# A third gating quarter moved to GpSimd inside the solve, with one eps step, the bias on TensorE and own banks for the last linears

## The diff under test

- GpSimd takes gating quarters 0, 1 and 2 (PC = 3); quarter 2 stands inside the solve, behind its first of three steps. ScalarE copies the up half of quarter 2 too. VectorE keeps quarter 3, in slot 39.
- The norms' two eps steps, one for the root mean squares and one for the layer norms, become one; factors in the squares' scale, in the weights and in the copy of the head sums make up for the common eps. The norm has 12 slots for 13.
- In the loop the bias is added to the linear by a second TensorE product with the identity, and GpSimd's addition goes.
- At the end the linears of segments 13 and 14 have banks of their own, which the norms read directly; w and bias of segment 15 are added by TensorE.

```diff
-NORM_SLOTS = (1, 2, 3, 4, 5, 7, 9, 10, 12, 13, 14, 15, 16)
+NORM_SLOTS = (1, 2, 3, 4, 5, 7, 9, 10, 12, 13, 14, 15)
-GATED_SLOTS = (36, 39)
+GATED_SLOTS = (39,)
-    PC = 2
+    PC = 3
+    BIAS_FROM = NSEG - 4
+    RMS_FACTOR = (LN_EPS / RMS_EPS) ** 0.5 / D
-        last_banks = (ps_h, ps_x)
+        last_banks = (ps_x, ps_z)
...
-            return ["rms"] * (lo < COL_Z) + ["ln"] * (hi > COL_Z) + ["seed"] \
-                + [*RSQRT_STEPS] + ["mean"] * (hi > COL_Z)
+            return ["eps", "seed", *RSQRT_STEPS] + ["mean"] * (hi > COL_Z)
...
         def solve(eng, tt, n, par, between=lambda: None):
...
                 tt(wc[:, :, j + 1:C], wc[:, :, j + 1:C], tmp, ALU.subtract).then_inc(solve_ok, 1)
+                if j == 0:
+                    between()
...
-            def add_w1b(n, h_done):
-                pe.wait_ge(w1b_ok, n + 1)
+            def add_w_and_bias(n, h_done):
+                pe.wait_ge(w1_ok, n + 1)
                 wait(pe, h_ok, h_done)
                 wait(pe, r_ok, n)
-                add(ps_h, w1b[n % 2], True)
+                add(ps_h, w1[n % 2], True)
+                mm(tok_h, ident[:], bias_b[:].unsqueeze(1).broadcast_to([P, J, D]), start=False, stop=False)
...
# TensorE, last_segments
                 down_alone(c)
+                add_w1b_apart(b, ps_h)
                 transpose_y(d)
...
-                linear_alone(b, d + 1)
+                linear_apart(b, ps_h)
                 transpose_xq_apart(c)
-                linear_alone(c, d + 1)
-                last_add_w1b(d)
+                add_w1b_apart(c, ps_p)
+                linear_apart(c, ps_p)
+                last_add_w_and_bias(d)
                 last_transpose_xq(d, 0)
+                last_linear(0)
                 last_transpose_xq(d, 1)
-                last_linear(0)
                 last_linear(1)
...
# GpSimd, body
                     quantise(s - 4)
-                if has(-4):
-                    add_bias(s - 4)
...
-                    solve(pool, tt, s + 1, 1 - par)
+                    solve(pool, tt, s + 1, 1 - par, lambda: gated(s - 2, 2) if has(-2) else None)
+                elif has(-2):
+                    gated(s - 2, 2)
...
# VectorE, last_segments
-                gated(c, 2)
                 gated(c, 3)
...
-                add_r(b)
-                moments("r13", r[b % 2], r_ok, b + 1)
+                moments("r13", tok_h, lin_ok, b + 1)
                 last_quantise(d, 0)
                 last_quantise(d, 1)
-                add_r(c)
-                moments("r14", r[c % 2], r_ok, c + 1)
+                moments("r14", tok_p, lin_ok, c + 1)
```

More of the change, by code:

```diff
@@ L191, in build @@
         newton = scan_bank[:, newton_at:newton_at + COLS]
-        last_banks = (ps_h, ps_x)
+        last_banks = (ps_x, ps_z)
+        tok_p = ps_p[:].rearrange("p (j d) -> p j d", j=J)
         outer_q = outer_bank[:, 0:TOK // 2].bitcast(BF16)
@@ L337, in prepare, with solve @@
                    kc[:, :, j:j + 1].broadcast_to([P, NCH, C - 1 - j, SL, DK]), ALU.mult).then_inc(pprod_ok, 1)
-        def solve(eng, tt, n, par):
+        def solve(eng, tt, n, par, between=lambda: None):
             wc = wu_rows[par][:].rearrange("p (c i) s e -> p c i s e", i=C)
@@ L553, in linear_alone, with add_w1b_apart, linear_apart @@
                 last.then_inc(lin_ok, 1)
+            def add_w1b_apart(n, bank):
+                pe.wait_ge(w1b_ok, n + 1 - BIAS_FROM)
+                if bank is ps_h:
+                    wait(pe, ssh_ok, NSEG)
+                    wait(pe, h_ok, NSEG)
+                    wait(pe, r_ok, n)
+                else:
+                    wait(pe, act_ok, (NSEG - 1) * VC + FC)
+                add(bank, w1b[n % 2], True)
+            def linear_apart(n, bank):
+                pe.wait_ge(xqT_ok, n + 1)
+                for j in range(J):
+                    for i, w in enumerate(w8part):
+                        last = mm(bank[:, j * P:(j + 1) * P], xqT[:, j * P:(j + 1) * P], w[:],
+                                  start=False, stop=(j == J - 1 and i == 2))
+                last.then_inc(lin_ok, 1)
             def down_alone(n):
@@ L577, in last_transpose_xq, with last_add_w_and_bias @@
                 last.then_inc(last_xqtr_ok, 1)
-            def last_add_w1b(n):
-                pe.wait_ge(w1b_ok, n + 1)
-                wait(pe, r_ok, n)
+            def last_add_w_and_bias(n):
                 wait(pe, silu_ok, n * FC + FC)
                 for half in range(2):
-                    mm(half_of(last_banks[half], half), ident[:], half_of(w1b[n % 2][:].rearrange("p j d -> p (j d)"), half),
-                       start=True, stop=False)
+                    pe.wait_ge(last_w_ok, half + 1)
+                    bank = half_of(last_banks[half], half)
+                    mm(bank, ident[:], half_of(w1[n % 2][:].rearrange("p j d -> p (j d)"), half), start=True, stop=False)
+                    mm(bank.rearrange("p (j d) -> p j d", d=D), ident[:],
+                       bias_b[:].unsqueeze(1).broadcast_to([P, J // 2, D]), start=False, stop=False)
             def last_linear(half):
@@ L600, in last_gate_up @@
                     wait(pe, silu_ok, n * FC - 1)
-                    wait(pe, act_ok, n * VC - 1)
+                    wait(pe, up_ok, n * PC)
                     wait(pe, xqT_ok, xq_done)
@@ L748, in body @@
                 if has(-4):
-                    add_w1b(s - 4, done(s))
+                    add_w_and_bias(s - 4, done(s))
                     linear(s - 4)
@@ L807, in _ @@
             activation = nc.scalar.activation
-            RMS = float(D) ** -0.5
+            RMS = (LN_EPS / RMS_EPS) ** 0.5
             def tiles(func, dst, src, accum=None, bias_of=None, scale_of=None, scale=1.0):
@@ L870, in scale_w @@
                 sc.wait_ge(norm_ok, normed)
-                wait(sc, w1b_ok, n - 1)
+                wait(sc, lin_ok, n - 1)
                 tiles(ACT.Identity, w1[n % 2], z[n % 2], scale_of=rs_z, bias_of=nmean_rs[:, 0:J]).then_inc(w1_ok, 1)
@@ L939, in last_w @@
             def last_w(n, name, src):
-                wait(sc, w1b_ok, n - 1)
+                wait(sc, lin_ok, min(n - 1, BIAS_FROM))
+                wait(sc, w1b_ok, n - 1 - BIAS_FROM)
                 last_scale(w1[n % 2], src, name).then_inc(w1_ok, 1)
@@ L973, in last_yout_half @@
                 for j in range(J // 2):
-                    last = activation(xh[:, j, :], tok_h[:, j, :], ACT.Identity, scale=last_rs[:, i, j:j + 1],
+                    last = activation(xh[:, j, :], last_banks[0][:, j * P:(j + 1) * P], ACT.Identity, scale=last_rs[:, i, j:j + 1],
                                       bias=last_shift[:, i, j:j + 1])
@@ L1018, in copy_head_sums @@
                 wait(sc, sums_out, n * 32)
-                activation(ssT[P // 2:P, :], ps_x[P // 2:P, :], ACT.Copy).then_inc(ssT_ok, 1)
+                activation(ssT[P // 2:P, :], ps_x[P // 2:P, :], ACT.Copy, scale=float(D) ** 3,
+                           bias=float(D) ** 3 * RMS_EPS - D * LN_EPS).then_inc(ssT_ok, 1)
             def negate_v(n):
@@ L1167, in last_segments @@
                 last_xqT(d, 1)
-                last_yout(b, "r13", r[b % 2])
-                last_yout(c, "r14", r[c % 2])
+                last_yout(b, "r13", tok_h)
+                last_yout(c, "r14", tok_p)
                 last_yout_half(d)
@@ L1224, in add_bias @@
                 pool.wait_ge(w1_ok, n + 1)
-                wait(pool, lin_ok, n)
                 tt(w1b[n % 2][:], w1[n % 2][:], bias_b[:].unsqueeze(1).broadcast_to([P, J, D]), ALU.add).then_inc(w1b_ok, 1)
@@ L1237, in add_bias_apart @@
                 tt(w1b[n % 2][:], w1[n % 2][:], bias_b[:].unsqueeze(1).broadcast_to([P, J, D]), ALU.add).then_inc(w1b_ok, 1)
[L1239 to L1242, removed]
             def body(s, par, pair_of, has):
@@ L1275, in last_segments @@
                 gated(c, 1)
+                gated(c, 2)
                 clip(b)
@@ L1281, in last_segments @@
                 add_bias_apart(c)
-                last_add_bias(d)
             pool.wait_ge(u_ok, 1)
@@ L1300, in scale_qkv_weights @@
                 for w in (wq, wk, wv, wb):
-                    V.tensor_scalar(w[:], w[:], ln1c[:, 0:1], None, ALU.mult).then_inc(qkv_w_scaled, 1)
+                    V.tensor_scalar(w[:], w[:], ln1c[:, 0:1], RMS_FACTOR, ALU.mult, ALU.mult).then_inc(qkv_w_scaled, 1)
             def scale_weights():
@@ L1305, in scale_weights @@
                 for w in (wg, wu):
-                    V.tensor_scalar(w[:], w[:], ln2c[:, 0:1], None, ALU.mult).then_inc(w_scaled, 1)
+                    V.tensor_scalar(w[:], w[:], ln2c[:, 0:1], RMS_FACTOR, ALU.mult, ALU.mult).then_inc(w_scaled, 1)
                 V.reciprocal(isc_inv[:], isc[:]).then_inc(w_scaled, 1)
@@ L1342, in norm @@
                         wait(dve, signal, value)
[L1343 to L1349, removed]
+                if step == "eps":
```

(3 more changed lines are left out.)

## The computation

```python
def attn(x):                              # 16 heads of 8
    n = rmsnorm(x, ln1)
    q, k = l2norm(silu(n @ Wq)), l2norm(silu(n @ Wk))
    v, beta = silu(n @ Wv), sigmoid(n @ Wb)
    # delta rule, token after token, S is 8x8 per head
    #   S = S + beta * k (x) (v - S k);  o = S q
    h = x + o @ Wo
    y = rmsnorm(h, ln2)
    return h + (silu(y @ Wg) * (y @ Wu)) @ Wd        # F = 512
def ffn(x):
    return fp8(clip(x / iscale)) * iscale @ (W8 * wscale) + bias
x = layernorm(x + attn(x))
x = layernorm(x + ffn(x))
```

## The kernel as it stood

| | |
|---|---|
| time, median of 3 runs | 614.02 us (610.64 to 614.27) |
| profiled execution, its own time | 612.67 us |
| its span | 610.9 us |
| mean granted TensorE clock | 0.935 |
| TensorE (PE) busy | 478.5 us, 78% |
| VectorE (DVE) busy | 544.3 us, 89% |
| ScalarE (ACT) busy | 413.0 us, 68% |
| GpSimd (POOL) busy | 460.9 us, 75% |
| chain that ended last | PE 38%, DVE 25%, POOL 19%, issue 9%, ACT 6% |

### Its profile

One profiled execution on the slowest core, in us unless ns is written; L12 is line 12 of the kernel. 1 busy time (PEld: TensorE's weight loads), 2 busy tenths in 40 slices (PEclk: granted clock), 3 DMA queues, 4 the chain that ended last, 5 costly groups with the idle time before them and its releaser, 6 DMA issues.

```text
span 610.9 us, 9022 instructions
## 1 busy us (share of the span) xinstructions
PE 478.5 (78%) x2121; PEld 301.7 (49%) x2121; DVE 544.3 (89%) x1463; ACT 413.0 (68%) x1282; POOL 460.9 (75%) x332
## 2 busy tenths in 40 slices
PE   3553556898898988898888897998888788789862
PEld 1111334464556564555555563656564465547541
DVE  3589999999999999999999998999999899977676
ACT  4661434767487897969697977788795838364473
POOL 1007676877989998989898997999898889865440
PEclk9776687999899999999999998999998989799996
DMA  5756053534435261716253535335260702021012
GB/s 139 151 122 135 1 93 92 89 98 81 106 57 129 51 152 28 161 33 129 58 102 102 97 108 93 111 68 119 51 137 23 152 12 71 1 69 28 10 34 52
DMA packets 205716, 51.07 MB, mean 84 GB/s; under 512 B 163168, under 2 KB 205408, under 8 KB 205664
## 3 DMA queue, kind: packets, MB, share of 16 engines
q1 hardware_dynamic: 205088, 50.24, 38.3%
q10 hardware_dynamic: 576, 0.26, 0.2%
HBM read 27.93 MB, written 22.54 MB: 83 GB/s over the span
## 4 chain that ended last, share of the span: by engine, by line
PE 38%; DVE 25%; POOL 19%; issue 9%; ACT 6%; DMA 0%; POOLq 0%; ACTq 0%; DVEq 0%
PE ps_p L518 15%; POOL qs_prod L301 9%; DVE states L1470 6%; DVE outer_bank L1461 4%; POOL wu_rows L352 4%; POOL solve_tmp L349 4%; DVE ws_prod L1454 4%; PE ps_z L637 4%; DVE scan_bank L1459 3%; PE ps_g L534 3%; PE ps_x L633 2%; PE ps_g L535 2%; PE ps_x L534 2%; PE ps_p L535 2%; PE ps_h L637 2%
## 5 line engine op out<-in xcount | busy, mean ns | idle before, releaser
L518 PE MATMUL ps_p<-qs_prod,ident 128*128 128x256 f32 x496 | 123.6, 406 | 41.2 <-POOL qs_prod L301 39.9
L1470 DVE TENSOR_TENSOR states<-states,outer_bank 128x128 f32<-128x128 f32 x512 | 145.5, 284 | 11.1
L301 POOL TENSOR_TENSOR qs_prod<-states,qn_rows 128x2048 f32<-128x2048 f32 (+1 forms) x32 | 144.6, 4526 | 1.7 <-DVE states L1470 1.4
L518 PEld LDWEIGHTS ps_p<-qs_prod,ident 128*128 128x128 f32 x496 | 99.7, 204 | 74.2 <-POOL qs_prod L301 51.3
L1459 DVE TENSOR_REDUCE scan_bank<-ws_prod 128x64 f32<-128x576 f32 x128 | 97.1, 759 | 3.2
L1454 DVE TENSOR_TENSOR ws_prod<-scan_bank,states 128x512 f32<-128x512 f32 x128 | 88.4, 691 | 5.3 <-DVE scan_bank L1442 0.5
L1461 DVE TENSOR_TENSOR outer_bank<-scan_bank,kb_rows 128x512 f32<-128x512 f32 x128 | 89.0, 695 | 2.4
L352 POOL TENSOR_TENSOR wu_rows<-wu_rows,solve_tmp 128x768 f32<-128x768 f32 (+2 forms) x45 | 57.7, 1281 | 3.5
L668 PE MATMUL ps_z<-wd,act 128*128 128x128 f32 x448 | 53.2, 277 | 3.4 <-DVE act L1430 3.4
L1215 POOL TENSOR_TENSOR act<-pool_gate,pool_up 128x512 f32<-128x512 f32 x30 | 38.2, 1274 | 21.9 <-ACT pool_up L834 16.4
L349 POOL TENSOR_TENSOR solve_tmp<-pair,wu_rows 128x768 f32<-128x768 f32 (+2 forms) x45 | 48.2, 1072 | 7.0 <-DVE pair L1479 4.6
(11 more groups left out here) (197 smaller groups left out, 1140.1 us busy)
## 6 DMA issues: line engine op xcount, KB each, us to landing
d_qkv<-qkvT SPq DMA_DIRECT2D x48, 256.0 KB, 4.6
raw<-d_qkv SPq DMA_DIRECT2D x32, 384.0 KB, 4.0
xr<-in_L_attn_hidden_states SPq DMA_DIRECT2D x64, 64.0 KB, 2.1
d_o<-o_lane SPq DMA_DIRECT2D x16, 256.0 KB, 2.2
oT<-d_o SPq DMA_DIRECT2D x16, 256.0 KB, 3.4
xa<-in_L_attn_hidden_states SPq DMA_DIRECT2D x62, 64.0 KB, 2.7
out<-yout SPq DMA_DIRECT2D x60, 64.0 KB, 2.2
d_stat<-ssT SPq DMA_DIRECT2D x32, 32.0 KB, 1.9
```

The source lines that it names most:

```text
L301: return tensor_tensor(qs_prod[half][:, :, cols].rearrange("p k (t s v) -> p t s v k", s=SL, v=DK), states[:, t0:t0 + count].rearrange("p ...
L518: last = mm(ps_o, ident[:], qs_prod[half][:, k, :], start=(k == 0), stop=(k == DK - 1))
L1470: V.tensor_tensor(states[:, t0 + i, :], states[:, (t0 + i - 1) % T, :], outer[:, i, :], ALU.subtract).then_inc(scan_ok, 1)
```

## On the chip

The kernel now needs 1.5% more time.

The changed kernel takes 621.62 us (median of 4 runs, 619.91 to 622.95) against 612.36 us before (4 runs, 610.64 to 614.27): ratio 1.0149, 95% interval 1.0099 to 1.0199. It is slower by 1.5%, 9.3 us. The profiled execution took 622.55 us, its span is 620.5 us, the mean granted TensorE clock 0.917.

A forecast was written before the change was run, and what follows sets the result against it. The prediction took the loop to be bound by a ring through TensorE, ScalarE and GpSimd, with VectorE almost as long: 614.0 + 3.3 (loop) - 1.4 (end), about 616 us, 8 times in 10 between 608 and 621 us.

The forecast's parts named there:

- the sum: Whole kernel: 614.0 us before, plus 3.3 for the loop, minus 1.4 at the end, about 616 us.
- the turn is set by a ring, and not by VectorE: Loop: the third gating product lengthens the path through TensorE, ScalarE and GpSimd, about 31.5 us of work, and VectorE waits.
- this ring would take 32.85 us, 0.25 us more than now: Loop turn: 31.5 us of ring work plus 1.35 us, the third gating product of 1.28 and a gap of 0.07.
- the right sign for the loop: Loop: slower, paying about 13 x 0.25 = 3 us.
- TensorE's added bias product and ScalarE's added copy fit in idle time: Loop: these two additions were claimed to fit in idle time; no cost was given for them.
- the turn's cost is the same in all turns: Loop: 0.25 us was charged for each of 13 turns, about 3 us; the last turn got no term of its own.
- the end gains 1.4 us: End: about 2.3 us of TensorE's 3.09 us idle return; the bias matmul before the last y transposes costs 0.9 us.
- The strongest way to the other side, VectorE's relief: More ring slack in most turns, VectorE's relief counting half, tail gaining 2 us more: about 606 us; over 1% faster 0.2.

## Afterwards

### Why the prediction was wrong

The prediction was 616 us, between 608 and 621 us, most likely within 1%. Measured were 621.62 us against 612.36 us, 1.5% slower, just above the range. That it is slower was forecast, but the loop does not lose time in the way that was given for it. In the terms of the sum: the loop was put at +3.3 us and lost 6.7 us in the profile, the last turn was put at nothing and lost 3.9 us, the end was put at -1.4 us and gained 1.1 us.

**The main cause.** The third gating product on GpSimd makes the kernel slower. With that quarter gated on VectorE again and all the rest of the change kept, the kernel took 605.24 us, 1.4% faster than before (614.00 us beside it); the rest of the change is a gain of 8.8 us, and the gating move takes some 16 us from it. The gating move put alone into the kernel before cost 4.9 us (618.88 us). It does so in three ways: undisturbed turns take 32.54 us where they took 31.80 us without the move; TensorE's clock falls in some turns, at 0.8 us each; and in the last turn the product stands ahead of the read-out product, which costs 3.9 us.

**That the turn is set by a ring, and not by VectorE, once a product is added.** The ring is the path from the transposes of y on TensorE through the gate and up projections, ScalarE's copies, GpSimd's gating, solve and read-out product, TensorE's first sums, the residuals and the second sums to the next transposes of y. This step was right. An undisturbed turn takes 32.54 us with the product in the solve, whether VectorE is busy 30.56 or 29.98 us of it (the latter with the padding), and 31.80 us without it, where VectorE is busy 30.41 us.

**That this ring would take 32.85 us, 0.25 us more than now.** Mis-sized, by 0.3 us. All the waiting counted in the ring was the 1.14 us ahead of the transposes of y. Behind it stands a longer wait, of ScalarE for the last step of VectorE's norm:

```profile
334.86 1.28 ACT L816 ACTIVATE y<-h,rs 128x128 f32<-128x128 f32 x4 [1.60 <-DVE nmean_rs L1363]
```

GpSimd waited there too, so that the first gating product started 4.99 us after the transposes of y, and 4.52 to 4.59 us after them in most turns of the changed kernel; and the time from the start of the read-out product to that of its sums was 4.80 us before and 4.61 us after. From the first gating product to the read-out product the path grew by 1.68 us, for the 1.35 us that were counted. The undisturbed turn thus came out 0.07 us shorter than the old one (32.54 against 32.61 us). The loop did not lose its 6.7 us there, and that the forecast had the right sign for the loop is luck.

**That TensorE's added bias product and ScalarE's added copy fit in idle time.** This step failed in the loop. They fit by the sum of durations. But ScalarE copies the third up half ahead of its work for the transposes of xn (the normed input of a later segment), and TensorE's idle time ahead of those grew from 1.82 to 2.31 us. In five of eight such turns the granted clock then fell from 1.00 to about 0.5 (2.4 to 1.2 GHz) for 3.5 us, the products of w and bias took 3.6 us for 2.1, and the read-out sums began 0.9 us late: 0.8 us a turn. With two useless products in that idle time these falls were gone, and the kernel, with more work, took 615.34 us; its loop took 424.75 us, against 425.06 us before the change. "TensorE: Matmul & The Clock Gate" of the Trainium skill, Part 1, says that the throttled state is the default and that activity releases it; the padded run agrees. The bias product did not bring the falls on, since the gating move alone has them too, but it made them dearer: turns with a fall took 32.85 to 33.08 us without it and 33.31 to 33.35 us with it, for 32.55 us without a fall.

Set against undisturbed turns, these five falls are 4.0 us of the loop's 6.7 us; the kernel before has falls of its own in the loop, one in a turn of 33.82 us. How much of the rest is the change's is not known: another execution with the same loop took 428.46 us for 431.74 us, with as many falls at this place, so some 3 us of it differ from one execution to the next.

**That the turn's cost is the same in all turns.** This step failed, and it is the surest of the misses: the last turn was left out, though the diff shows its branch. It has no solve, and the third gating product, which waits 1.74 us for ScalarE, stands before the read-out product: that begins 6.66 us after the first gating, for 3.65 us before. The way out of the loop, from the last turn's first gating product to that of the next segment, grew from 23.55 to 27.48 us, 3.9 us, more than any turn. With the two exchanged in that turn alone it took 24.67 us and the kernel 617.34 us.

**That the end gains 1.4 us.** Right: it gained 1.1 us. TensorE's wait of 3.09 us is gone, but the moments of the last product still start only 612.19 us into the span, 1.5 us behind its end (610.69 us), since VectorE is at the norms of segments 13 and 14 first.

**The strongest way to the other side, VectorE's relief.** The relief of the quarter was never seen at work, since the ring takes over with the same move. What the rest of the change gave was larger than the 0.16 us of the eps step that was counted: with both quarters on VectorE a turn falls from 32.61 to 31.80 us, of which 0.45 us are VectorE's bit operation, which took 0.90 us before, where it began earlier inside a GpSimd instruction, and 0.45 us then.

Of the span's 9.6 us, 6.7 us are the loop, 3.9 us the way out and -1.1 us the end. That the clock falls after idle times of 2.3 us in some turns and not in others stays open.

### What to carry to other kernels

When work moves from one saturated engine to another, follow the ring it lands in, but also ask what stands behind it on each in-order engine: a helper copy of 0.6 us ahead of what TensorE waits for cost 0.8 us a turn here, where the clock fell behind it. Look at the first and last turns by themselves, where the work that a slot was meant to hide between is missing. When several edits come together, time each alone: here a gain of 1.4% was hidden by one move. And before a stretch of one profile is explained to the microsecond, look at the same stretch in a second execution: here the same loop differed by 3.3 us.

### What the runs showed of the hardware

An idle time of TensorE only 0.5 us longer (2.31 for 1.82 us) went with clock falls of 3.5 us in five of eight turns, and never did so at this place behind 1.82 us. Filling it with 1.7 us of useless products took them away and made the kernel 1% faster (615.34 for 621.62 us).

VectorE's bit operation on 512 elements of SBUF took 0.42 us alone. Where it began inside a GpSimd instruction and took longer than that, it ended 0.28 to 0.29 us behind that instruction's end, in every such case of all six profiles and however long it took: 1.95 us in the last turn of the changed kernel, 4.71 us in one turn of the kernel with both quarters on VectorE (474.36 + 4.71 = 479.07 us, where GpSimd's product ended at 478.79 us). The turn with it took 37.09 us for 31.80 us.

```profile
553.13 4.53 POOL L303 TENSOR_TENSOR qs_prod<-states,qn_rows 128x2048 f32<-128x2048 f32 x1
...
555.98 1.95 DVE L1390 TENSOR_SCALAR magic<-xs_round 128x512 int32<-128x512 int32 x1
```

"SBUF — State Buffer" of the Trainium skill, Terms, says that GpSimd and VectorE lock one pair of ports for a whole instruction, so that the loser waits; the ends of these two agree, but no run here took the other engine away.
